# Complex-state attention: the state kept at every second frame, with the drives of a pair summed on TensorE

## The chip, the cores and the metric

The kernel runs as one program on all 8 cores of a Trainium2 chip. Each core takes one of the 8 sequences; the cores exchange nothing. The metric is the device time of the slowest core, in microseconds (us), as a median over runs. The engines are named PE (TensorE), DVE (VectorE), ACT (ScalarE), POOL (GpSimd) and SP (SyncE, which only issues DMAs here).

## What is computed

The reference is an audio tower: a tokenizer, a complex-state attention, a mixture of experts, a state-space block, three more layer pairs. The change touches the complex-state attention of layer 0 alone. Cut to what matters:

```
q, k, v = projections of the layer-normed x, (367 frames, 8 heads, 32)
kv[l]   = k[l, i] * v[l, j]                          # 32 x 32 lanes a head
ph      = phazor / |phazor| * exp(-|phazor|)         # complex, one per lane
conv[l] = sum over m <= l of  ph^(l-m) * phazor_init * kv[m]
state[l] = conv[l] + last_conv_init * ph^(l+1)
out[l, h, j] = sum over i of q[l, i] * Re(state[l][i, j])
out = out @ wout_w.T + wout_b
```

With ph = r * e^(i*theta), the kernel turns the state back by theta at each frame. What is left is a recurrence with the real decay r, s[l] = r * s[l-1] + drive[l], one for the real and one for the imaginary part. "Turning" multiplies the parts by the tables of cosine and sine and adds them, which gives the real part.

## The kernel before, in words

There are 8 heads of 32 x 32 lanes, 1024 a head: 8 tiles (TILES) of 128 lanes, each tile with 4 columns j (PER_TILE) by 32 rows i. The 367 frames are cut into 8 spans (SPANS) of 46 (SPAN). A step n is one span of one head, n = 8h + c; there are 64. The turn tables start anew at each span, so one table of 46 frames serves all spans of a head, and a "carry" (L813) moves the last state of a span to the next. Each row of a scan is 2 first terms (TERMS) and 46 frames, 8 tiles of it in a line, with decays 0, 1, 1 at its head, so that one scan serves 8 recurrences.

What each engine does in a step, in the program order of that engine:

- POOL: drive(h, c), L704: u times the drive table, real and imaginary, 736 elements, into the SBUF buffer state. There is one such buffer for each of two heads, with 8 spans each, so drive(n) waits only for z_ready of 15 steps before, and for u of its whole head. For the next pair of heads POOL also builds turn and drive tables: small levels at the start of an even head (L115 to L124), the sums of level 16 at c = 6, those of level 32 at c = 1 of the odd head, and at the end of the odd head the drive sums (L151) and the carries (L156 to L159).
- DVE: for n in order: two scans (L807), real and imaginary, out of SBUF into two PSUM banks; turn(n) (L778), 736 elements, back into state; the carry (L813); make_u(n + LEAD) (L771), with LEAD = 12, while there is such a u; with_q(n - 1) (L787), the z of the step before.
- PE: for n in order: fill_v(n + LEAD + 1) (L511), v spread over lanes; add_parts(n) (L520), which waits for turned n + 1 and for q_done n, and sums real and imaginary turned parts by two products with the identity (128 x 128, 368 columns); then, by c, k and q of later heads (L482, L488), v rows (L494, L501, L504), and sum_rows (L535), 128 x 32 products in four column tiles that sum z over i.
- ACT: copies of k, q and v out of PSUM, the decays of a head into a PSUM bank (L626), and products for the tables, tile by tile (L130, L145).

LEAD lets u run 12 steps ahead of the scans. One bank, V_BANK, holds v for one u at a time, and one bank, Z_BANK, holds the summed parts for one z at a time.

The stage before it, tokenize, builds on POOL the tables of the first 8 tiles and ends with a barrier of all engines; DVE builds those of the next 8 at the start of the attention. SP issues its weight loads in tokenize, and those of the next layer at the start of the attention.

## Time and profile before

| | |
|---|---|
| median of 3 runs | 701.66 us (699.42 to 716.8) |
| the profiled execution's own time | 700.08 us |
| its span, on the slowest core (core 3) | 698.3 us |
| spans of the cores | 694.7 to 698.3 us |
| busy over the span | PE 514.4 (74%), DVE 530.0 (76%), ACT 306.9 (44%), POOL 238.4 (34%) |
| the attention, first scan to last z | 44.3 to 280.2 |

Rows of the trace give times from the span's start. "Idle before" names whose event ended the wait. A matmul with fp32 operands leaves two records, so a count of 4 is two products. Matmuls are pipelined: a duration in the timeline reaches from the first start to a modelled end.

### The profile page before, as it was taken

To read this page: it belongs to the slowest core of one execution; us is meant where nothing else is said; L and a number is where in the kernel's file an instruction comes from. 1 tells how busy PE (TensorE), PEld (TensorE's weight loads), DVE (VectorE), ACT (ScalarE), POOL (GpSimd) and SP (SyncE) were. 2 spreads that over 40 slices of the span, in tenths; PEclk is the share of its full clock that TensorE was granted. 3 is DMA by queue.
4 is the path that set the end of the run, shared out by engine and by line. 5 is a ranking of instruction groups with operands and counts; after the bars stand their busy time and mean duration, and the time that the engine had idled before them with its cause. 6 is when DMAs were issued, how large, how long until landed. Compare 5 with 4: busy or idle time off the path is not lost. (4 is left out here: it accounts for less than half of the span.)

```text
span 698.3 us, 7479 instructions; the slowest of 8 cores (694.7 to 698.3 us)
## 1 busy us (share of the span) xinstructions
PE 514.4 (74%) x2298; PEld 283.4 (41%) x2298; DVE 530.0 (76%) x977; ACT 306.9 (44%) x678; POOL 238.4 (34%) x261
## 2 busy tenths in 40 slices
PE   6767667775666767897277778998898366667997
PEld 3523223232222222554033335786644211126776
DVE  6679999999999998474999996578252799943311
ACT  4355544443540000435456552542114498875441
POOL 5796693685745420100366660121200000000000
PEclk9879999999997868999579999999669755559999
DMA  5300000000000000560000000000420000000000
GB/s 125 115 9 0 0 0 1 0 1 1 0 1 0 0 0 1 147 239 0 0 2 0 1 0 1 2 0 1 131 112 1 0 1 0 1 0 1 1 1 11
DMA packets 8122, 15.90 MB, mean 23 GB/s; under 512 B 3889, under 2 KB 6674, under 8 KB 7314
## 3 DMA queue, kind: packets, MB, share of 16 engines
q1 hardware_dynamic: 8082, 15.42, 7.0%
q8 instruction: 18, 0.29, 0.2%
q14 instruction: 22, 0.18, 0.1%
HBM read 15.23 MB, written 0.19 MB: 22 GB/s over the span
## 5 line engine op out<-in xcount | busy, mean ns | idle before, releaser
L520 PE MATMUL ps<-phz_state,ident 128*128 128x368 f32 x256 | 109.7, 556 | 21.1 <-DVE phz_z L787 20.1
L704 POOL TENSOR_TENSOR phz_state<-phz_u,phz_drive 128x736 f32<-128x736 f32 x64 | 101.3, 1611 | 44.7 <-DVE phz_u L771 41.6
L807 DVE TENSOR_TENSOR_SCAN ps<-ps,phz_state 128x384 f32<-128x384 f32 x128 | 115.3, 946 | 0.1
L520 PEld LDWEIGHTS ps<-phz_state,ident 128*128 128x128 f32 x256 | 49.3, 213 | 60.6 <-issue 32.9
L1795 PE MATMUL ps<-wave_wav,wave_pick 128*32 128x367 f32 x256 | 42.8, 819 | 33.8 <-ACT wave_wav L1818 33.8
L511 PE MATMUL ps<-phz_v_parts,phz_to_lanes 96*128 96x367 bf16 x64 | 21.5, 350 | 56.5 <-DVE phz_u L771 56.5
L1144 POOL TENSOR_TENSOR ssm_h<-ssm_u,ssm_b_lane 128x734 f32<-128x734 f32 x32 | 51.7, 1618 | 31.5 <-DVE ssm_hc L1210 17.5
L778 DVE TENSOR_TENSOR phz_state<-ps,phz_turn 128x736 f32<-128x736 f32 x64 | 59.1, 924 | 2.2
L1218 DVE TENSOR_TENSOR_SCAN ssm_h<-ps,ssm_h 128x734 f32<-128x734 f32 x32 | 53.7, 1677 | 1.6 <-POOL ssm_h L1144 1.1
L1077 PE MATMUL ps<-ssm_hc,ident 128*128 128x367 f32 x128 | 46.7, 489 | 0.0
L1304 PEld LDWEIGHTS ps<-moe_w,moe_hid 128*128 128x128 f32 x384 | 45.2, 192 | 3.8 <-issue 0.5
L1304 PE MATMUL ps<-moe_w,moe_hid 128*128 128x128 f32 x384 | 45.4, 275 | 0.3 <-DVE moe_acc L1456 0.3
L1907 POOL MEMSET win_mask<- 128x256 f32 x1 | 0.3, 311 | 126.6 <-issue 126.6
L1294 PE MATMUL ps<-normed,moe_w 128*128 128x367 f32 x128 | 42.6, 476 | 0.5 <-DVE normed L402 0.5
L130 ACT ACTIVATE phz_prod<-phz_turn 128x32 f32<-128x32 f32 (+1 forms) x192 | 41.5, 308 | 2.2 <-POOL phz_turn L124 2.1
L1347 ACT ACTIVATE moe_hid<-ps,moe_b 128x367 f32<-128x367 f32 x64 | 33.6, 564 | 19.2 <-PE ps L1294 18.2
L511 PEld LDWEIGHTS ps<-phz_v_parts,phz_to_lanes 96*128 96x128 bf16 x64 | 6.1, 99 | 87.4 <-DVE phz_u L771 75.6
L771 DVE SCALAR_TENSOR_TENSOR phz_u<-ps,phz_vb,phz_k_rep 128x367 f32<-128x367 f32 x64 | 37.2, 591 | 4.2 <-PE ps L511 4.2
L1812 ACT ACTIVATE wave_wav<-wave_idx,wave_minus_pi 128x2208 f32<-128x2208 int32 x16 | 34.2, 2135 | 6.0 <-DVE wave_idx L1872 6.0
L787 DVE TENSOR_TENSOR phz_z<-ps,phz_q_rep 128x368 f32<-128x368 f32 x64 | 34.0, 532 | 3.3 <-PE ps L520 3.3
L1795 PEld LDWEIGHTS ps<-wave_wav,wave_pick 128*32 128x32 f32 x256 | 9.6, 159 | 65.9 <-ACT wave_wav L1818 42.5
L608 ACT CAST phz_v_parts<-ps 32x367 bf16<-32x367 f32 x24 | 10.9, 456 | 54.8 <-PE ps L504 47.3
(427 smaller groups left out, 977.0 us busy)
## 6 DMA issues: line engine op xcount, KB each, us to landing
moe_w<-in_moe_w SPq DMA_DIRECT2D x4, 2048.0 KB
moe_w<-in_moe_w SPq DMA_DIRECT2D x2, 1024.0 KB, 6.8
phz_wk<-in_wk_w SPq DMA_DIRECT2D x1, 512.0 KB
phz_wq<-in_wq_w SPq DMA_DIRECT2D x1, 512.0 KB
moe_gamma<-in_moe_gamma SPq DMA_DIRECT2D x1, 512.0 KB
moe_b<-in_moe_b SPq DMA_DIRECT2D x1, 512.0 KB
tok_w<-in_tok_kernel SPq DMA_DIRECT2D x1, 256.0 KB, 3.5
ssm_w_in<-in_ssm_w_in SPq DMA_DIRECT2D x1, 256.0 KB, 2.7
```

The source lines that it names most:

```text
L130: ins = self.nc.scalar.activation(self.products(c, m)[:, :, tile, :], self.turn[:, :, tile, 0:m], ACT.Copy, scale=self.turn[:, c, tile, n ...
L520: ins = nc.tensor.matmul(g.ps[:, Z_BANK, 0:TILES * SPAN].rearrange("p (a c) -> p a c", c=SPAN), g.ident[:, :], state[h % 2][:, part, c, :, ...
L704: ins = nc.gpsimd.tensor_tensor(state[h % 2][:, :, c, :, TERMS:], u[h % 2][:, :, c * SPAN:(c + 1) * SPAN].unsqueeze(1).broadcast_to(shape) ...
L771: stt(u[h % 2][:, t, 0:FRAMES], g.ps[:, v_bank(n), 0:FRAMES], g.vbias[:, n:n + 1], k_rep[h % 2][:, :], ALU.add, ALU.mult).then_inc(u_done, 1)
L778: tt(state[h % 2][:, :, c, :, TERMS:], scanned_state()[:, :, :, TERMS:], g.turn_tab[pair % TABLES][:, :, side * TILES:(side + 1) * TILES, ...
L807: nc.vector.tensor_tensor_scan(g.ps[:, STATE_BANK + part, 0:SCANNED], decays(h), mine, 0.0, ALU.mult, ALU.add).then_inc(scanned, 1)
L1077: ins = nc.tensor.matmul(g.ps[:, Y_BANKS[k], 0:FRAMES], g.ident[:, :], hc[st % RING][:, k, :], start=(st == 0), stop=(st == states - 1))
L1144: nc.gpsimd.tensor_tensor(h[st % 4][:, :, :], u[:, :, :], b_lane[st % RING][:, :].unsqueeze(1).broadcast_to([DIM, parts, FRAMES]), ALU.mul ...
L1218: nc.vector.tensor_tensor_scan(flat, d_a[st % sides], flat, 0.0, ALU.mult, ALU.add).then_inc(scanned, 1)
L1294: nc.tensor.matmul(g.ps[:, k, 0:FRAMES], w.w1[:, e, k * DIM:(k + 1) * DIM], x[:, 0:FRAMES], start=True, stop=True).then_inc(up_ready, 1)
L1304: ins = nc.tensor.matmul(out, hid[e % 2][:, k, c * DIM:(c + 1) * DIM], w.w2[:, e, k, :], start=(k == 0), stop=(k == inner - 1))
L1795: ins = nc.tensor.matmul(g.ps[group * rows:(group + 1) * rows, SUM_BANK, 0:FRAMES], g.wave_pick[:, part, n * rows:(n + 1) * rows], wav[b % ...
```

## The change

1. The scan keeps the state at every second frame. PE sums the drives of a pair of frames: add_blocks(n), two products with the identity whose moving operand takes every second frame, 2 x 8 x 23 = 368 columns each, into a PSUM bank (two banks, by n % 2). Drives of a span lie in SBUF, now in two buffers (by n % 2). The drive table carries the factor r^2 at the first frame of a pair, 1 at the second.
2. One scan of 2 x 8 x 25 = 400 elements, in place in that bank, takes the place of two of 384. Its decays are r^2, and lie in SBUF.
3. turn(n) reads each block state twice (an operand with step 0), and its table carries a factor r at the second frame (late_turns).
4. The drives of a frame itself, and of the frame ahead of it in the pair, are kept out of the state: near_keys multiplies q by k on POOL, once a head; sum_same and sum_last sum it on PE; DVE multiplies by v; two products a group of four heads add it ahead of the projection.
5. add_parts sums the turned parts in 64-row quadrants: 8 products of 64 x 64, 184 columns each, of which those of the upper four tiles cross the halves and go to a second bank. A copy of row_pick with its halves swapped (crossed_pick) makes up for it.
6. In PE's loop add_parts(n) comes first, then add_blocks(n + 2), then fill_v(n + LEAD + 1).

The diff, cut to its core:

```diff
     def drive_products_by_tile(self, tiles):
         for tile in tiles:
             for c in range(2):
-                at = self.mine.start + tile
-                ins = self.nc.scalar.activation(self.products(c, SPAN)[:, :, tile, :], self.turn[:, :, tile, :], ACT.Copy,
-                                                scale=self.g.init[:, c, at:at + 1])
+                for p in range(STRIDE):
+                    at = self.mine.start + tile
+                    ins = self.nc.scalar.activation(self.in_block(self.products(c, SPAN), p)[:, :, tile, :],
+                                                    self.in_block(self.turn, p)[:, :, tile, :], ACT.Copy,
+                                                    scale=self.g.starts[:, c, p, at:at + 1])
...
             tables.turns(done)
-            pool.wait_ge(params_loaded, 48)
+            done(tables.carries())
+            pool.wait_ge(decays_ready, 1)
+            done(tables.late_turns())
             tables.drives(done)
-
-            pool.wait_ge(decays_ready, 1)
-            tables.carries()
...
+            def add_blocks(n):
+
+                pe.wait_ge(drive_done, n + 1)
+                wait_from(pe, turned, n - 1)
+                wait_from(pe, carry_step, n)
+                for p in range(STRIDE):
+                    ins = nc.tensor.matmul(rows_of(BLOCK_BANKS[n % 2])[:, :, :, TERMS:], g.ident[:, :],
+                                           driven[n % 2][:, :, :, p:SPAN:STRIDE], start=(p == 0), stop=(p == STRIDE - 1))
+                ins.then_inc(paired, 1)
+
             def add_parts(n):
+
                 h, c = divmod(n, SPANS)
                 pe.wait_ge(turned, n + 1)
                 wait_from(pe, q_done, n)
                 for part in range(2):
-                    ins = nc.tensor.matmul(g.ps[:, Z_BANK, 0:TILES * SPAN].rearrange("p (a c) -> p a c", c=SPAN),
-                                           g.ident[:, :], state[h % 2][:, part, c, :, TERMS:],
-                                           start=(part == 0), stop=(part == 1))
+                    for crossed in range(2):
+                        tiles = slice(crossed * TILES // 2, (crossed + 1) * TILES // 2)
+                        out = g.ps[:, CROSSED_BANK if crossed else Z_BANK, 0:TILES // 2 * SPAN]
+                        for side in range(2):
+                            rows = slice(side * HALF, (side + 1) * HALF)
+                            to = 1 - side if crossed else side
+                            ins = nc.tensor.matmul(out[to * HALF:(to + 1) * HALF, :].rearrange("p (a c) -> p a c", c=SPAN), g.ident[rows, rows],
+                                                   back[n % 2][rows, part, tiles, :], start=(part == 0), stop=(part == 1))
                 ins.then_inc(z_ready, 1)
...
             for n in range(steps):
                 h, c = divmod(n, SPANS)
+                add_parts(n)
+                if n + 2 < steps:
+                    add_blocks(n + 2)
                 if n + LEAD + 1 < LANE_TILES:
                     fill_v(n + LEAD + 1)
-                add_parts(n)
+                if c == 1 and h % HEAD_GROUP == 0:
+                    fill_v_rep(h // HEAD_GROUP)
+                if c == 4:
+                    sum_same(h)
+                if c == 6 and h % HEAD_GROUP == HEAD_GROUP - 1:
+                    sum_last(h // HEAD_GROUP)
...
-                wait_from(pool, z_ready, n - 2 * SPANS + 1)
+                wait_from(pool, paired, n - 1)
                 shape = [DIM, 2, TILES, SPAN]
-                ins = nc.gpsimd.tensor_tensor(
-                    state[h % 2][:, :, c, :, TERMS:],
+                nc.gpsimd.tensor_tensor(
+                    driven[n % 2][:, :, :, :],
                     u[h % 2][:, :, c * SPAN:(c + 1) * SPAN].unsqueeze(1).broadcast_to(shape),
-                    g.drive_tab[pair % TABLES][:, :, side * TILES:(side + 1) * TILES, :], ALU.mult)
-                if c == 0:
-
-                    ins = nc.gpsimd.tensor_copy(state[h % 2][:, :, 0, :, 0:TERMS],
-                                                g.first_terms[:, :, h * TILES:(h + 1) * TILES, :])
-                ins.then_inc(drive_done, 1)
+                    g.drive_tab[pair % TABLES][:, :, side * TILES:(side + 1) * TILES, :], ALU.mult).then_inc(drive_done, 1)
...
+            def near_keys(h):
+
+                pool.wait_ge(k_read, h + 1)
+                pool.wait_ge(q_read, h + 1)
+                wait_from(pool, same_summed, h)
+                wait_from(pool, last_summed, h // HEAD_GROUP)
+                q, k = q_rep[h % 2], k_rep[h % 2]
+                nc.gpsimd.tensor_tensor(last_k[:, h % HEAD_GROUP, :], q[:, 1:FRAMES:STRIDE], k[:, 0:FRAMES - 1:STRIDE], ALU.mult)
+                nc.gpsimd.tensor_tensor(same_k[:, :], q[:, 0:FRAMES], k[:, :], ALU.mult).then_inc(same_done, 1)
...
-                            tables.level_sums(n).then_inc(levels_ready, 1)
+                            ins = tables.level_sums(n)
+                            if n == LARGE_LEVELS[-1]:
+                                done(ins)
+                                done(tables.carries())
+                                ins = tables.late_turns()
+                            ins.then_inc(levels_ready, 1)
                     drive(h, c)
+                    if c == 0 and h == 0:
+                        near_weights()
+                    if c == 1:
+                        near_keys(h)
...
             def turn(n):
                 h, c = divmod(n, SPANS)
                 pair, side = divmod(h, 2)
-                dve.wait_ge(scanned, 2 * (n + 1))
-                tt(state[h % 2][:, :, c, :, TERMS:], scanned_state()[:, :, :, TERMS:], g.turn_tab[pair % TABLES][:, :, side * TILES:(side + 1) * TILES, :], ALU.mult).then_inc(turned, 1)
+                dve.wait_ge(scanned, n + 1)
+                wait_from(dve, z_ready, n - 1)
+                blocks = rows_of(BLOCK_BANKS[n % 2])[:, :, :, TERMS - 1:ROW - 1].unsqueeze(4).broadcast_to([DIM, 2, TILES, BLOCKS, STRIDE])
+                tt(back[n % 2][:, :, :, :].rearrange("p k a (m q) -> p k a m q", q=STRIDE), blocks,
+                   g.turn_tab[pair % TABLES][:, :, side * TILES:(side + 1) * TILES, :].rearrange("p k a (m q) -> p k a m q", q=STRIDE),
+                   ALU.mult).then_inc(turned, 1)
...
-                for part in range(2):
-                    mine = state[h % 2][:, part, c, :, :].rearrange("p a c -> p (a c)")
-                    nc.vector.tensor_tensor_scan(g.ps[:, STATE_BANK + part, 0:SCANNED], decays(h), mine, 0.0, ALU.mult, ALU.add
-                                                 ).then_inc(scanned, 1)
+                nc.vector.tensor_tensor_scan(g.ps[:, BLOCK_BANKS[n % 2], 0:SCANNED], decays[h % 2][:, :, :].rearrange("p a c -> p (a c)"),
+                                             g.ps[:, BLOCK_BANKS[n % 2], 0:SCANNED], 0.0, ALU.mult, ALU.add).then_inc(scanned, 1)
                 turn(n)
                 if c + 1 < SPANS:
 
-                    ends = scanned_state()[:, :, :, TERMS + SPAN - 1].rearrange("p i a -> p a i")
+                    dve.wait_ge(paired, n + 2)
```

near_weights, once in the whole stage, makes the weights of the near terms on POOL. Eleven loads of 0.1 to 128 KB follow the early ones on SP (crossed_pick, a second layout of the output weights, eight pieces of the v bias). On DVE first_of copies the first terms of a head into the bank where the carry did nothing before.

## Rows read from the trace of the kernel before

**Rows 1.** Windows: stage and a bare stretch; length, engines' busy us, clock, DMA share, GB/s.
```profile
44.30:280.20 235.90, 161.09 (x518) 68.81 (x518) 230.32 (x364) 82.32 (x321) 130.62 (x133) 0.90 0.00 1
222.00:228.00 6.00, 5.50 (x9) 2.47 (x10) 5.93 (x10) 0.00 (x0) 0.00 (x0) 0.50 0.00 1
```

**Rows 2.** Waits in 44 to 280: engine, line, releaser; us in total, times, longest.
```profile
POOL phz_state L704 <- DVE phz_u L771: 41.6, 4, 16.9
```

**Rows 3.** Timeline of one step, 210 to 216: start, us, engine, line, operation [idle before].
```profile
211.14 1.80 DVE L807 TENSOR_TENSOR_SCAN ps<-ps,phz_state 128x384 f32<-128x384 f32 x2
...
211.37 1.48 PE L520 MATMUL ps<-phz_state,ident 128*128 128x368 f32 x4 [0.21 <-DVE phz_z L787]
...
212.98 0.92 DVE L778 TENSOR_TENSOR phz_state<-ps,phz_turn 128x736 f32<-128x736 f32 x1
213.82 0.18 DVE L813 TENSOR_TENSOR phz_state<-ps,phz_carry 128x32 f32<-128x32 f32 x1
213.92 0.59 DVE L771 SCALAR_TENSOR_TENSOR phz_u<-ps,phz_vb,phz_k_rep 128x367 f32<-128x367 f32 x1
214.43 0.53 DVE L787 TENSOR_TENSOR phz_z<-ps,phz_q_rep 128x368 f32<-128x368 f32 x1
...
214.87 1.80 DVE L807 TENSOR_TENSOR_SCAN ps<-ps,phz_state 128x384 f32<-128x384 f32 x2
...
215.10 1.48 PE L520 MATMUL ps<-phz_state,ident 128*128 128x368 f32 x4 [0.21 <-DVE phz_z L787]
```

**Rows 4.** Groups: the scan (min/median/max ns, first to last start), product, drive, table product.
```profile
L807 DVE TENSOR_TENSOR_SCAN ps<-ps,phz_state x128: 934/946/965, 44.3 to 275.6; 128x384 f32<-128x384 f32 x128
...
L520 PE MATMUL ps<-phz_state,ident 128*128 128x368 f32 x256 | 109.7, 556 | 21.1 <-DVE phz_z L787 20.1
L704 POOL TENSOR_TENSOR phz_state<-phz_u,phz_drive 128x736 f32<-128x736 f32 x64 | 101.3, 1611 | 44.7 <-DVE phz_u L771 41.6
...
L145 ACT ACTIVATE phz_prod<-phz_turn,phz_init 128x92 f32<-128x92 f32 x96 | 25.8, 358 | 0.2
```

**Rows 5.** Timeline, PE: full products, column tiles, and a full product behind column tiles.
```profile
163.00 1.48 PE L520 MATMUL ps<-phz_state,ident 128*128 128x368 f32 x4 [0.21 <-DVE phz_z L787]
164.31 0.78 PE L501 MATMUL ps<-normed,phz_wv 128*96 128x367 f32 x2
...
263.83 1.45 PE L535 MATMUL ps<-phz_z,phz_row_pick 128*32 128x367 f32 x8
...
265.21 2.59 PE L520 MATMUL ps<-phz_state,ident 128*128 128x368 f32 x4
...
269.93 0.82 PE L535 MATMUL ps<-phz_z,phz_row_pick 128*32 128x367 f32 x8
...
279.50 0.52 PE L535 MATMUL ps<-phz_z,phz_row_pick 128*32 128x92 f32 x16
```

**Rows 6.** Timeline of one step without u, at the lower clock.
```profile
249.78 0.53 DVE L787 TENSOR_TENSOR phz_z<-ps,phz_q_rep 128x368 f32<-128x368 f32 x1
...
250.46 2.79 PE L520 MATMUL ps<-phz_state,ident 128*128 128x368 f32 x4 [1.65 <-DVE phz_z L787]
...
253.29 0.54 DVE L787 TENSOR_TENSOR phz_z<-ps,phz_q_rep 128x368 f32<-128x368 f32 x1 [0.20 <-PE ps L520]
```

**Rows 7.** Timeline, POOL: first drive sums, and first drive behind the next small tables.
```profile
81.07 3.44 POOL L151 TENSOR_TENSOR phz_drive<-phz_prod 128x736 f32<-128x736 f32 x2 [5.40 <-ACT phz_prod L145]
...
91.75 1.61 POOL L704 TENSOR_TENSOR phz_state<-phz_u,phz_drive 128x736 f32<-128x736 f32 x1
```

**Rows 8.** Timeline: entry into the stage (POOL, PE) and SP's last early loads.
```profile
25.58 0.20 POOL L159 TENSOR_TENSOR phz_carry<-phz_turn,phz_neg_r 128x8 f32<-128x8 f32 x1
...
40.50 1.60 POOL L704 TENSOR_TENSOR phz_state<-phz_u,phz_drive 128x736 f32<-128x736 f32 x1
...
26.11 0.83 PE L494 MATMUL ps<-normed,phz_wv 128*96 128x367 f32 x2 [0.88 <-PEq L181]
...
9.79 2.83 SPq L88 DMA_DIRECT2D phz_wout<-in_wout_w  x4
```

More of the change, by code:

```diff
@@ L39 @@
 TERMS = 2
+STRIDE = 2
+BLOCKS = SPAN // STRIDE
 HEAD_GROUP = DIM // WIDTH
+PHZ_LOADS, NEAR_LOADS = 13, 11
 class Steps:
@@ L132, in level_products_by_tile, with in_block, late_turns @@
         return ins
+    def in_block(self, table, p):
+        return table[:, :, :, p:SPAN:STRIDE]
+    def late_turns(self):
+        late = self.in_block(self.turn, 1)
+        return self.eng.tensor_tensor(late, late, self.g.r[:, self.mine].unsqueeze(1).unsqueeze(3)
+                                      .broadcast_to([DIM, 2, self.count, BLOCKS]), ALU.mult)
     def drive_products(self):
         for c in range(2):
-            ins = self.eng.tensor_tensor(
-                self.products(c, SPAN), self.turn,
-                self.g.init[:, c, self.mine].unsqueeze(1).unsqueeze(3).broadcast_to([DIM, 2, self.count, SPAN]), ALU.mult)
+            for p in range(STRIDE):
+                ins = self.eng.tensor_tensor(
+                    self.in_block(self.products(c, SPAN), p), self.in_block(self.turn, p),
+                    self.g.starts[:, c, p, self.mine].unsqueeze(1).unsqueeze(3)
+                    .broadcast_to([DIM, 2, self.count, BLOCKS]), ALU.mult)
         return ins
@@ L437, in v_bank, with rows_of @@
         return FIRST_V_BANKS[n % 2] if n < LEAD else V_BANK
-    def decays(h):
-        return g.ps[:, DECAY_BANKS[h % 2], 0:SCANNED]
-    def scanned_state():
-        return g.ps[:, STATE_BANK:STATE_BANK + 2, 0:SCANNED].rearrange("p k (a c) -> p k a c", a=TILES)
+    def rows_of(bank):
+        return g.ps[:, bank, 0:SCANNED].rearrange("p (k a c) -> p k a c", k=2, c=ROW)
     with ExitStack() as ctx:
@@ L452, in phazor_attention @@
         u = [s.sb(f"u{p}", [DIM, TILES, SPANNED]) for p in range(2)]
-        state = [s.sb(f"state{p}", [DIM, 2, SPANS, TILES, TERMS + SPAN]) for p in range(2)]
-        second_prod = [state[1][:, :, c, :, TERMS:] for c in range(2)]
+        driven = [s.sb(f"driven{p}", [DIM, 2, TILES, SPAN]) for p in range(2)]
+        back = [s.sb(f"back{p}", [DIM, 2, TILES, SPAN]) for p in range(2)]
+        decays = [s.sb(f"decays{p}", [DIM, 2 * TILES, ROW]) for p in range(2)]
+        second_prod = back
+        same_k = s.sb("same_k", [DIM, FRAMES])
+        last_k = s.sb("last_k", [DIM, HEAD_GROUP, ODD])
+        near_c = s.sb("near_c", [DIM, STRIDE, LANE_TILES, PER_TILE])
+        near_re, near_im = (s.sb(n, [DIM, LANE_TILES]) for n in ("near_re", "near_im"))
+        v_rep = s.sb("v_rep", [DIM, FRAMES])
+        near_same = s.sb("near_same", [DIM, 2, FRAMES])
+        near_last = s.sb("near_last", [DIM, 2, ODD])
         z = [s.sb(f"z{p}", [DIM, TILES, SPANNED]) for p in range(2)]
@@ new lines, in sum_last @@
+            def sum_last(group):
+                pe.wait_ge(same_out, group + 1)
+                for k in range(HEAD_GROUP):
+                    h = group * HEAD_GROUP + k
+                    ins = nc.tensor.matmul(g.ps[k * WIDTH:(k + 1) * WIDTH, NEAR_BANK, 0:ODD],
+                                           near_c[:, 1, h * TILES:(h + 1) * TILES, :].rearrange("p t a -> p (t a)"),
+                                           last_k[:, k, :], start=True, stop=True)
+                ins.then_inc(last_summed, 1)
@@ L593, in _ @@
             sum_rows(HEADS - 1, by_column, slice(three_quarters, FRAMES))
+            pe.wait_ge(last_out, 2)
+            for group in range(2):
+                nc.tensor.matmul(g.ps[:, KQ_BANK, 0:FRAMES], g.wout_rows[:, group, :], near_same[:, group, :],
+                                 start=(group == 0), stop=False)
+                nc.tensor.matmul(g.ps[:, KQ_BANK, 1:FRAMES:STRIDE], g.wout_rows[:, group, :], near_last[:, group, :],
+                                 start=False, stop=False)
             pe.wait_ge(out_copied, 2)
@@ L745, in _ @@
                     tables.drive_sum(0)
-                    tables.drive_sum(1)
-                    done(tables.carries())
+                    done(tables.drive_sum(1))
         @block.vector
@@ L760, in _ @@
             second = TurnTables(nc, g, 0, slice(TILES, PAIR), nc.vector, second_prod)
-            second.turns(Steps(dve, second_step))
-            second.carries().then_inc(second_turned, 1)
+            second_done = Steps(dve, second_step)
+            second.turns(second_done)
+            second_done(second.carries())
+            second.late_turns().then_inc(second_turned, 1)
             def make_u(n):
@@ L2042, in audio_tower @@
                 (g.obias[:, :], "wout_b"))] + [(g.wout[column * WIDTH:(column + 1) * WIDTH, :, :], rows, g.phz_loaded)
-                                              for column, rows in enumerate(column_rows)])
+                                              for column, rows in enumerate(column_rows)]
+                     + [(dst, src, g.near_loaded) for dst, src in near])
             phazor_attention(nc, g, moe0_loads)
```

139 lines of the change are left out of this document (106 added, 33 removed).

## The prediction

> **What bounds the kernel now.** I read the windows first [rows 1]: the complex-state attention takes 235.9 us of the span, and in it DVE is busy 230.3, PE 161.1, POOL 130.6, ACT 82.3. The waits [rows 2] say that POOL stood still for DVE's u. So DVE's program order is the bound. The timeline of one step [rows 3] gives the spacing of its instructions, start to start: the two scans take 211.14 to 212.98, 1.84; the turn to 213.82, 0.84; the carry 0.10; u 0.51; z 0.44. Sum 3.73 us, and the next pair of scans starts at 214.87, 3.73 after 211.14. 52 of the 64 steps have a u, the last 12 have none and take 3.73 - 0.51 = 3.22. 52 x 3.73 + 12 x 3.22 = 232.6, so 3.3 of the 235.9 is something else, mostly steps at the end in which z waited for PE at the lower clock [rows 6].
>
> **DVE's side of the change.** One scan of 16 x 25 = 400 elements stands for two of 384. A scan is 0.946 [rows 4]; 400/384 of it is 0.985, and a start of the turn 0.04 behind its end gives 1.02 for 1.84. The turn still writes 736 elements (0.84), each block state read twice. That both operands' places change (state in PSUM, decays in SBUF) is not in the trace: 384 elements in 946 ns is 2.46 ns each where the turn needs 1.25, so the scan's own recurrence sets its rate, and I take no change; it has 0.6 us of cover below. DVE alone: 1.02 + 0.84 + 0.10 + 0.51 + 0.44 = 2.91, and 2.40 without u. That would be 0.82 x 64 = 52 us less. I don't believe that it arrives, because of PE.
>
> **PE's loop.** add_parts(n) still waits for z(n-1), the last thing in DVE's step n. Behind it PE now has add_blocks(n+2) and only then fill_v, which was ahead of it before. DVE's carry of step n+1 waits for add_blocks(n+2), and its u waits for that fill_v. So this is a closed ring: z, add_parts, add_blocks, fill_v, u, z. Link by link, from the end of a z:
> - z ends 214.96, PE's product starts 215.10 [rows 3]: 0.14.
> - add_parts: 8 products of 64 x 64 x 184, 16 records, since each fp32 product leaves two. Four records of 368 columns take 1.48 to the end, and the next product starts 1.31 after the first [rows 5], so a record of 368 streams for about 0.308 and one of 184 for 0.154. Whether four quadrants run at once is not in the trace; the nearest row is the row picks: 8 records of 367 columns in four column tiles take 0.82, not 8 x 0.308 = 2.46 [rows 5], so four ran side by side (two rounds, 0.62, and a fill of 0.2). 16 records of 92 take 0.52 [rows 5], so issue is no limit. Bounds: 4 rounds of 0.154 = 0.62 (all four), 1.23 (two at once), 2.46 (one by one). I take 0.62, as four tiles did run together.
> - From column tiles back to the full array: 8 tile records at the lower clock start 263.83, the full product 265.21 [rows 5]: 1.38 against two rounds of 0.62 x 2 = 1.23. So 0.15; bounds 0 and 0.2.
> - add_blocks: 4 records as add_parts had, 1.31 to the next start, 1.48 to the end. Its moving data has stride 2, which no row shows: bounds 1.31 (no cost) and 2.5 (half rate). I take 1.31, the duration of the nearest row, the same count of columns.
> - fill_v 0.33, then DVE 0.04 behind the end as z in [rows 6] (253.25 to 253.29), u 0.51, z 0.53 [rows 3].
>
> Sum: 0.14 + 0.62 + 0.15 + 1.31 + 0.33 + 0.04 + 0.51 + 0.53 = **3.63 us**, against 3.73 now. Without u the carry closes it: 0.14 + 0.62 + 0.15 + 1.48 + 0.04 + 0.10 + 0.53 = 3.06 against 3.22. The ring was there before too, with slack: in [rows 6] it is z 249.78, product 250.46 to 253.25, z 253.29, 3.51 at half clock, more than 3.22. Now it binds always, and DVE's 0.82 turns into a wait of about 0.6 ahead of the carry and u.
> 52 x 0.10 = 5.2 less; 12 x 0.16 = 1.9 less, and the last two steps have no add_blocks and fall to about 2.40, 1.3 less. Together **-8.4**.
>
> **The clock.** The stage has 0.90 granted on the mean, and 0.50 in a bare stretch of it [rows 1], which is 20% of its time at 1.2 instead of 2.4 GHz, in stretches where PE streams little: a bare step has 1.23 + 0.15 of 3.73. It cost only part of the 3.3, as PE had slack. Now 0.62 + 1.23 + 0.15 of 3.63 streams, so I expect it less, 5% of the stage; but each such step pays the second half of its PE links, about 2.0. 12 us at 5.6 a step is 2 steps, 4.3, instead of 3.3: **+1.0**. Bounds: nothing (-3.3) and 20% (8.4 steps, 17, so +14).
>
> **PE's other work** starts behind fill_v, at 2.22 + 0.24, and has until 3.77: 1.3 us. A full product of 367 columns is 2 x 0.308 and some 0.08, 0.7; k, q, or v rows with a bf16 part (0.95) fit; q with four picks (0.7 + 0.77) and sum_same with four picks (0.69 + 0.77) are 0.1 to 0.2 over, once a head each, and sum_same has no cover in the last head. **+2.5**. sum_last and v_rep fit. near_same's and near_last's products on DVE (4 x 0.44) fall in its wait.
>
> **POOL.** The drive keeps its 736 elements, 1.61 [rows 4], and first terms go to DVE in the carry's place. New: near_keys, 184 + 367 elements a head, by the drive's 2.19 ns each 1.2; near_weights once, some 2.6 (five small steps and two of 256 elements); late_turns 1.6 a pair. By sum POOL has room: 130.6 [rows 1] + 8 x 1.2 + 2.6 + 3 x 1.6 is 148 of 230. But its buffers shrink from 16 steps to 2: drive(n) waits for add_blocks(n-2). It ran ahead to hide its tables; now it can't. The longest block stands between heads 1 and 2, drive sums to the last small level, 81.07 to 91.75 [rows 7], 10.68, less the four carries that move away (0.2 each as in [rows 8]): 9.85; the same between 3 and 4. Timed from the z that starts PE's iteration 8h-5: add_blocks(8h-3) ends at 2.43, drive 1.6, block 9.85, drive 1.6: 15.5. PE wants it at 3 x 3.63 + 0.91 = 11.8. Stall 3.7, twice: **+7.4**. Bounds 0 and 12. Between 5 and 6 only sums (3.4 [rows 7]) stand there: 9.1, in time. Level 32 in an odd head (two sums under 0.8, carries 0.8, late_turns 1.6: 4.0) stands between drives 0 and 1, and 4.0 + 1.2 of near_keys fits the same lead.
> ACT: 96 products of 92 elements become 192 of 46. One takes 25.8 / 96 = 0.27 [rows 4]; half-size ones cost between half of that and all: 0 to 26 more on 82 busy of 236. I take 20, hidden: they are due at POOL's block, 4 steps later. If late they show in q's fill, which waits for ACT's k.
>
> **Entry and end.** POOL's tokenizer tables end at 25.78 and PE starts the stage at 26.11 [rows 8]; POOL is the last there. late_turns of 8 tiles (368 elements, half of 1.72 [rows 7]) and a few waits come ahead: 1.2 (bounds 0 and 2). The first scan starts at 44.3 [rows 4]. Drive 0, now 40.50 to 42.1 [rows 8], comes 1.2 later, its blocks need 1.5 more, to 44.9, so the first scan slips by 1. near_weights (2.6) stands ahead of drive 1, which so ends near 47.5 and its blocks 49; near_keys (1.2) ahead of drive 2, to 50.3, its blocks near 52, and the second carry behind them near 52.5. Now that carry ends near 44.3 + 3.3 (the first steps have no z) + 2.8 = 50.2. So **+2.5** in all (bounds 1 and 6). The 11 small loads follow the wout loads, issued up to 12.6 [rows 8], at 0.5 to 0.7 each: SP is done by 20 and stands until 26, and PE wants them at 45; no cost, and late they would hold PE's first add_parts. At the end 8 records of near products (1.8) stand ahead of the projection while ACT copies (0.5), less 0.6 from a shorter last add_parts and some start-up: **+0.5**.
>
> **Sum.** -8.4 + 1.0 + 2.5 + 7.4 + 2.5 + 0.5 = +5.5. The profiled execution is 700.08 (span 698.3 and 1.8 around it), 1.6 below the median of 701.66: 705.6, say **706**.
>
> **Rivals.**
> - Two quadrants at a time. Each output bank is written by two row groups (rows 0 to 63 and 64 to 127) that follow each other. If they exclude one another, add_parts is 1.23, the ring 4.25, 0.61 x 64 = 39 more; POOL's stalls shrink by 2 each: 706 + 39 - 4 = 741, slower. It decides as soon as add_parts takes more than 0.72. For it: no row shows row groups. Against: the column tiles ran four abreast.
> The Trainium skill states this very rule in "TensorEngine Tiling (Array Packing)", Gotcha 1: PSUM Pressure: different row tiles can't use one PSUM bank at the same time; by it the time would be 741. In "TensorE: Matmul & The Clock Gate", Part 3, 16 tiles of rows and columns together gave 10.6 times; by that four quadrants do run together. No row here decides between the two.
> - DVE stays the bound, 2.91 a step: 52 less, POOL's stalls 6 each and the other terms as above give 666. It needs PE's add_parts and add_blocks inside 1.86, where they sum to 2.4; only my reading of the order could be wrong.
> - Clock: the ring at half clock for 20% of the stage: 13 more than the term above, 719. For it: the 20% now. Against: PE streams half as much again.
> - Stride-2 moving data at half rate: 1.2 x 64 = 77 more, less the stalls, 776.
> - A ring of 3.48 (no switch cost) takes 9.6 off, no POOL stall 7.4: 689.
>
> **Chances.** The forecast's case, 693 to 714, 0.50; two quadrants 0.17; clock 0.12; stride, or POOL and ACT later than I hold, 0.08; the short ring 0.08; DVE bound 0.05. A measurement of this kernel can tell about 2% (14 us) from no change. Faster 0.13, same 0.50, slower 0.37. Range 689 to 744: it leaves out DVE bound, the stride case and halves of their neighbours.
>
> **What would show it.** In the new trace: one scan of about 985 ns; steps of 3.6 with DVE idle 0.5 to 0.7 ahead of carry and u, released by PE; add_parts' 16 records in about 0.8 (1.4 if two at once); add_blocks 1.5; POOL ending its block between heads 1 and 2 with PE waiting some 4 us for a drive; a granted clock above 0.9. Steps of 2.9 with DVE over 95% busy would make it wrong, and so would steps over 4.

## The result, and the profile after

The changed kernel takes 722.96 us (median of 10 runs), the kernel before 700.54 beside it (10 runs). The ratio is 1.0313, with a 95% interval of 1.0284 to 1.0341: slower by 3.1%, where 706 and "no change" had been forecast. 723 lies inside the range of 689 to 744, but in its upper half, and the sum had most of it wrong. The profiled execution took 725.09, 25.0 more than the one before. In some executions the cores of one die show a lower granted clock and take longer: the ratios leave these out, the medians do not, and where a profile below shows it, cores of the other die are read.

The page of the kernel after, its busy times and then groups (columns as in [rows 4], idle before and releaser behind the last bar):

```profile
span 723.3 us, 9857 instructions; the slowest of 8 cores (714.9 to 723.3 us)
...
PE 563.6 (78%) x3366; PEld 318.6 (44%) x3366; DVE 490.2 (68%) x928; ACT 327.1 (45%) x776; POOL 259.9 (36%) x283
...
L803 POOL TENSOR_TENSOR phz_driven<-phz_u,phz_drive 128x736 f32<-128x736 f32 x64 | 103.2, 1616 | 94.0 <-PE ps L550 93.2
L550 PE MATMUL ps<-phz_driven,ident 128*128 128x368 f32 x256 | 105.9, 537 | 3.0 <-POOL phz_driven L803 3.0
L566 PE MATMUL ps<-phz_back,ident 64*64 64x184 f32 x1024 | 56.0, 333 | 46.5 <-DVE phz_z L929 45.9
...
L952 DVE TENSOR_TENSOR_SCAN ps<-phz_decays,ps 128x400 f32<-128x400 f32 x64 | 63.0, 984 | 0.1
```

The windows, the attention from its first scan to its last z, and 3.4 us of head 4 behind a wait (columns as in [rows 1]):

```profile
203.20:206.60 3.40, 3.40 (x13) 1.21 (x14) 1.91 (x4) 0.00 (x0) 1.12 (x1) 0.57 0.00 0
...
47.00:301.30 254.30, 205.02 (x1573) 101.80 (x1573) 189.00 (x311) 100.41 (x410) 148.51 (x146) 0.95 0.00 1
```

Against [rows 1] DVE is busy for 41.3 us less, as meant (230.3 to 189.0), and the stage lasts 18.4 longer (235.9 to 254.3). The mean clock of the stage rose (0.90 to 0.95), so the mean doesn't explain it; where the clock falls it costs more than before, as the steps below show. The waits of the slowest core (core 2) in the stage say where DVE's gain is (us in total, times, longest):

```profile
POOL phz_driven L803 <- PE ps L550: 93.2, 45, 5.3
...
PE ps L566 <- DVE phz_z L929: 45.9, 45, 2.8
DVE ps L959 <- PE ps L550: 43.9, 55, 2.6
...
DVE ps L936 <- PE ps L550: 10.2, 8, 4.0
DVE phz_u L898 <- POOL phz_driven L803: 9.3, 6, 1.5
```

In [rows 2] POOL waited for u. Now PE waits for DVE's z, DVE for PE's add_blocks, and POOL for the same add_blocks: a ring, closed in every step. One step of the timeline, DVE and PE:

```profile
214.46 0.53 DVE L929 TENSOR_TENSOR phz_z<-ps,phz_q_rep 128x368 f32<-128x368 f32 x1
214.91 0.98 DVE L952 TENSOR_TENSOR_SCAN ps<-phz_decays,ps 128x400 f32<-128x400 f32 x1
...
215.14 0.85 PE L566 MATMUL ps<-phz_back,ident 64*64 64x184 f32 x16 [1.23 <-DVE phz_z L929]
...
215.93 1.56 PE L550 MATMUL ps<-phz_driven,ident 128*128 128x368 f32 x4
215.93 0.92 DVE L907 TENSOR_TENSOR phz_back<-ps,phz_turn 128x736 f32<-128x736 f32 x1
...
217.33 0.32 PE L540 MATMUL ps<-phz_v_parts,phz_to_lanes 96*128 96x367 bf16 x1
...
217.53 0.20 DVE L959 TENSOR_TENSOR ps<-ps,phz_carry 128x32 f32<-128x32 f32 x1 [0.67 <-PE ps L550]
...
217.69 0.60 DVE L898 SCALAR_TENSOR_TENSOR phz_u<-ps,phz_vb,phz_k_rep 128x367 f32<-128x367 f32 x1
...
218.20 0.53 DVE L929 TENSOR_TENSOR phz_z<-ps,phz_q_rep 128x368 f32<-128x368 f32 x1
```

From z to z it is 3.74, against 3.73 in [rows 3]: z to product 0.68, add_parts 0.79, add_blocks 1.40, fill_v and the start of u 0.36, u 0.51. Steps without u take 3.17 (3.22 before). Beyond the ring itself, the loss is in single steps that are longer than it. The first kind is span 4 of each of heads 0 to 5 (5.32 once, 5.39 five times); here DVE's u stands for POOL's drive:

```profile
232.55 0.20 DVE L959 TENSOR_TENSOR ps<-ps,phz_carry 128x32 f32<-128x32 f32 x1 [0.74 <-PE ps L550]
232.59 1.61 POOL L803 TENSOR_TENSOR phz_driven<-phz_u,phz_drive 128x736 f32<-128x736 f32 x1 [2.18 <-PE ps L550]
...
234.29 0.60 DVE L898 SCALAR_TENSOR_TENSOR phz_u<-ps,phz_vb,phz_k_rep 128x367 f32<-128x367 f32 x1 [1.54 <-POOL phz_driven L803]
...
235.48 0.85 PE L566 MATMUL ps<-phz_back,ident 64*64 64x184 f32 x16 [2.82 <-DVE phz_z L929]
```

The second is the change from head 1 to 2, where POOL's block of tables makes the drive late; this is the forecast stall. The last two lines are core 7's, the others core 2's:

```profile
107.19 3.17 POOL L803 TENSOR_TENSOR phz_driven<-phz_u,phz_drive 128x736 f32<-128x736 f32 x2
...
108.84 2.82 PE L550 MATMUL ps<-phz_driven,ident 128*128 128x368 f32 x4 [1.95 <-POOL phz_driven L803]
...
111.70 0.20 DVE L936 COPY ps<-phz_first_terms 128x32 f32<-128x32 f32 x1 [3.96 <-PE ps L550]
...
108.85 1.56 PE L550 MATMUL ps<-phz_driven,ident 128*128 128x368 f32 x4 [1.95 <-POOL phz_driven L803]
...
110.45 0.20 DVE L936 COPY ps<-phz_first_terms 128x32 f32<-128x32 f32 x1 [2.69 <-PE ps L550]
```

PE waits 1.95 for the drive on both cores. On core 7 that is all, and the step takes 5.76, 2.0 over the ring.

The third kind follows such waits: the granted clock falls. In head 4 it is 0.57 from 203.2 to 206.6, 1.2 GHz in most of it, after PE had stood still for 2.20 us; add_blocks takes 2.27 there instead of 1.56. Steps of this kind follow the waits of heads 0, 2, 3 and 4. A fifth fall comes behind the wait for the drive between heads 1 and 2, and it is the longest:

```profile
202.28 0.85 PE L566 MATMUL ps<-phz_back,ident 64*64 64x184 f32 x16 [2.20 <-DVE phz_z L929]
203.06 2.27 PE L550 MATMUL ps<-phz_driven,ident 128*128 128x368 f32 x4
...
108.10:118.40 10.30, 8.33 (x28) 4.06 (x28) 3.87 (x8) 7.01 (x31) 6.21 (x6) 0.50 0.00 0
...
114.64 2.82 PE L550 MATMUL ps<-phz_driven,ident 128*128 128x368 f32 x4
```

So core 2 takes 7.17 and then 5.80 for the two steps at this change of heads, 5.5 over the ring: 2.0 is the wait, as on core 7, and 3.5 is the lower clock.

### The profile page after: what moved, and what is told of

Read it like the earlier page. It is cut to its first block and busy times, and to the rows that moved or that the text cites. A ratio compares the mean times of both kernels' runs of the same rounds, so it can differ in the third digit from the quotient of the medians.

```text
span 723.3 us, 9857 instructions; the slowest of 8 cores (714.9 to 723.3 us)
## 1 busy us (share of the span) xinstructions
PE 563.6 (78%) x3366; PEld 318.6 (44%) x3366; DVE 490.2 (68%) x928; ACT 327.1 (45%) x776; POOL 259.9 (36%) x283
## 5 line engine op out<-in xcount | busy, mean ns | idle before, releaser
L803 POOL TENSOR_TENSOR phz_driven<-phz_u,phz_drive 128x736 f32<-128x736 f32 x64 | 103.2, 1616 | 94.0 <-PE ps L550 93.2
L550 PE MATMUL ps<-phz_driven,ident 128*128 128x368 f32 x256 | 105.9, 537 | 3.0 <-POOL phz_driven L803 3.0
L566 PE MATMUL ps<-phz_back,ident 64*64 64x184 f32 x1024 | 56.0, 333 | 46.5 <-DVE phz_z L929 45.9
L566 PEld LDWEIGHTS ps<-phz_back,ident 64*64 64x64 f32 x1024 | 35.3, 135 | 79.5 <-issue 78.3
L952 DVE TENSOR_TENSOR_SCAN ps<-phz_decays,ps 128x400 f32<-128x400 f32 x64 | 63.0, 984 | 0.1
L550 PEld LDWEIGHTS ps<-phz_driven,ident 128*128 128x128 f32 x256 | 45.4, 197 | 39.6 <-issue 18.7
L907 DVE TENSOR_TENSOR phz_back<-ps,phz_turn 128x736 f32<-128x736 f32 x64 | 59.1, 924 | 2.2
L898 DVE SCALAR_TENSOR_TENSOR phz_u<-ps,phz_vb,phz_k_rep 128x367 f32<-128x367 f32 x64 | 37.7, 598 | 14.1 <-POOL phz_driven L803 9.3
L160 ACT ACTIVATE phz_prod<-phz_turn,phz_starts 128x46 f32<-128x46 f32 x192 | 44.4, 326 | 0.2
L959 DVE TENSOR_TENSOR ps<-ps,phz_carry 128x32 f32<-128x32 f32 x56 | 11.1, 199 | 43.9 <-PE ps L550 43.9
```

What stands on the lines that cost most here:

```text
L160: ins = self.nc.scalar.activation(self.in_block(self.products(c, SPAN), p)[:, :, tile, :], self.in_block(self.turn, p)[:, :, tile, :], ACT ...
L550: ins = nc.tensor.matmul(rows_of(BLOCK_BANKS[n % 2])[:, :, :, TERMS:], g.ident[:, :], driven[n % 2][:, :, :, p:SPAN:STRIDE], start=(p == 0 ...
L566: ins = nc.tensor.matmul(out[to * HALF:(to + 1) * HALF, :].rearrange("p (a c) -> p a c", c=SPAN), g.ident[rows, rows], back[n % 2][rows, p ...
L803: nc.gpsimd.tensor_tensor(driven[n % 2][:, :, :, :], u[h % 2][:, :, c * SPAN:(c + 1) * SPAN].unsqueeze(1).broadcast_to(shape), g.drive_tab ...
L907: tt(back[n % 2][:, :, :, :].rearrange("p k a (m q) -> p k a m q", q=STRIDE), blocks, g.turn_tab[pair % TABLES][:, :, side * TILES:(side + ...
L952: nc.vector.tensor_tensor_scan(g.ps[:, BLOCK_BANKS[n % 2], 0:SCANNED], decays[h % 2][:, :, :].rearrange("p a c -> p (a c)"), g.ps[:, BLOCK ...
```

## The experiments

**a1_u3: a third buffer for u.** Theory: DVE's make_u writes the u of head h+2 at span 4 of head h, over the buffer of head h, and its old wait for the last drive of head h now costs something since drives are held back to two steps ahead. A third buffer (its pad zeroed as the others') lets u be written at once; drives stay two ahead.

```diff
-        u = [s.sb(f"u{p}", [DIM, TILES, SPANNED]) for p in range(2)]
+        u = [s.sb(f"u{p}", [DIM, TILES, SPANNED]) for p in range(3)]
...
-                    wait_from(dve, drive_done, (h - 1) * SPANS)
+                    wait_from(dve, drive_done, (h - 2) * SPANS)
```

> A third u buffer, so that u of head h waits for the drives of head h-3 and not of head h-2. Theory (missed wait): in the changed kernel u of a head's first tile, made at span 4, waits for the last drive of that same head, which the two drive buffers hold back; six steps take 5.39 instead of 3.74 us, and the lower clock that follows some of them costs some 6 more. Without it: span-4 steps at 3.74 to 3.8, 10 to 16 us less, 706 to 712. Rival (PE's near-term product together with the row picks makes span 4 long): those steps stay at 5.4 and the time at 722.

725.74 us (5 runs), ratio 1.0326 (1.0254 to 1.0398), where 706 to 712 was expected: no gain. The cause of the wait is shown all the same: span 4 takes 3.8 in head 0 and 3.9 in heads 1 to 5, and no step at the lower clock follows it. But the stall of the head change grew, and came a second time between heads 3 and 4 (a step of 8.84). Core 4, between heads 1 and 2, and in the last line between heads 3 and 4:

```profile
106.99 2.82 PE L550 MATMUL ps<-phz_driven,ident 128*128 128x368 f32 x4 [3.46 <-POOL phz_driven L803]
...
109.85 0.20 DVE L937 COPY ps<-phz_first_terms 128x32 f32<-128x32 f32 x1 [5.46 <-PE ps L550]
...
115.63 0.20 DVE L960 TENSOR_TENSOR ps<-ps,phz_carry 128x32 f32<-128x32 f32 x1 [2.57 <-PE ps L550]
...
174.02 2.82 PE L550 MATMUL ps<-phz_driven,ident 128*128 128x368 f32 x4 [3.43 <-POOL phz_driven L803]
```

PE's wait for the drive grew from 1.95 to 3.46, by what u had waited (1.54); the rest of these long steps is the lower clock (add_blocks 2.82). What u doesn't wait for, POOL's block is late by: the two waits stand in one another's shadow. Cores 4 to 7 took 711.6 to 714.5, after's 716.3 to 720.0, so some 5 are gained in the profile; the timed runs don't show it.

**a2_deep4: four drive buffers** instead of two, everything else as in the change.

```diff
-        driven = [s.sb(f"driven{p}", [DIM, 2, TILES, SPAN]) for p in range(2)]
+        driven = [s.sb(f"driven{p}", [DIM, 2, TILES, SPAN]) for p in range(4)]
...
-                wait_from(pool, paired, n - 1)
+                wait_from(pool, paired, n - 3)
```

> Four drive buffers instead of two, so POOL may run four steps ahead. Theory (the loss of POOL's lead is the cost behind both the span-4 wait and the stall between heads 1 and 2): both go, 10 us and 5.5 us, and part of the time at the lower clock: 16 to 22 less, 700 to 706. Rival (only the table block matters, the span-4 wait has another cause): 5 less, 717.

713.03 us (6 runs; the kernel before 703.50 beside it), with too few comparable runs for a ratio. Cores 4 to 7 of the profile took 698.3 to 701.2, 18 less than after's. Normal steps are 3.74, span 4 is 3.9, nothing stalls at the head changes, and no step is at the lower clock. So both kinds of long step, and the lower clock behind them, come from one thing: POOL's lead of two.

**a3_full: add_parts on the full array**, 4 records of 368 columns as before, in place of 16 of 184 in quadrants. As nothing crosses the halves then, z reads the one bank and all its sums over i use row_pick, as before the change.

```diff
...
-                        out = g.ps[:, CROSSED_BANK if crossed else Z_BANK, 0:TILES // 2 * SPAN]
...
-                            ins = nc.tensor.matmul(out[to * HALF:(to + 1) * HALF, :].rearrange("p (a c) -> p a c", c=SPAN), g.ident[rows, rows],
-                                                   back[n % 2][rows, part, tiles, :], start=(part == 0), stop=(part == 1))
+                    ins = nc.tensor.matmul(g.ps[:, Z_BANK, 0:TILES * SPAN].rearrange("p (a c) -> p a c", c=SPAN),
+                                           g.ident[:, :], back[n % 2][:, part, :, :], start=(part == 0), stop=(part == 1))
...
```

> The sum of turned parts by full-array products into one bank as before, everything else as changed. Theory (a ring z, add_parts, add_blocks, fill_v, u, z sets the step, and four quadrants run at once, 16 records in 0.62 plus fill): add_parts grows from 0.79 to 1.31 up to the next product, the step from 3.74 to 4.25, 64 x 0.52 = 33 more: 750 to 756. Rival (DVE sets the step, or the quadrants bring nothing): 722 within 4.

759.5 us (4 runs, 753.72 to 811.53), with too few comparable runs for a ratio. Steps are 4.16, without u 3.60. Core 4:

```profile
201.76 1.48 PE L560 MATMUL ps<-phz_back,ident 128*128 128x368 f32 x4
203.07 1.46 PE L550 MATMUL ps<-phz_driven,ident 128*128 128x368 f32 x4
204.37 0.32 PE L540 MATMUL ps<-phz_v_parts,phz_to_lanes 96*128 96x367 bf16 x1
204.53 0.78 PE L517 MATMUL ps<-normed,phz_wq 128*128 128x367 f32 x2
```

A link of the ring that grows by 0.52 (0.79 to 1.31) shows in the step as 0.42: the other 0.10 comes back in add_blocks, 1.30 behind a full product (203.07 to 204.37) and 1.40 behind quadrants (215.93 to 217.33). The quadrants are worth 0.42 a step, 27 us over 64, where 33 was expected, and PE's loop does set the step.

**a4_dve_slack: one more product on DVE in each step**, of 256 elements, behind the turn.

```diff
                 turn(n)
+                tt(spare[n % 2][:, 0:256], g.normed[:, 0:256], g.normed[:, 0:256], ALU.mult)
```

> One more DVE product of 256 elements (0.36 us from start to start) between turn and carry in each step; it computes nothing that is used. Theory (DVE waits 0.67 us ahead of the carry for add_blocks, so it has that much slack): the wait shrinks to 0.3 and the time stays within 3 us of 722. Rival (DVE is the bound as it was before): 64 x 0.36 = 23 more, 745.

733.75 us (4 runs, 729.3 to 776.5), ratio 1.0407 (1.0329 to 1.0485), an interval that overlaps the change's own (1.0284 to 1.0341). The time was expected within 3 us of 722, and that missed: what the timed runs have more is not explained. Steps stay at 3.74 (core 2: scans at 216.94 and 220.68):

```profile
218.80 0.42 DVE L956 TENSOR_TENSOR phz_spare<-normed 128x256 f32<-128x256 f32 x1
219.56 0.20 DVE L961 TENSOR_TENSOR ps<-ps,phz_carry 128x32 f32<-128x32 f32 x1 [0.33 <-PE ps L551]
```

The wait shrank from 0.67 to 0.33 and took the product in. The profile's cores are 2.4 longer on the mean (720.5 against 718.1), where 64 times its 0.36 in a step that DVE bounds would be 23. DVE has slack in the ring, about as much as it waits.

**b1_early_v_deep4: fill_v back ahead of add_parts**, its place before the change, with four drive buffers. u then doesn't wait for PE; only the carry does.

```diff
...
+                if n + LEAD + 1 < LANE_TILES:
+                    fill_v(n + LEAD + 1)
                 add_parts(n)
...
-                if n + LEAD + 1 < LANE_TILES:
-                    fill_v(n + LEAD + 1)
```

> Four drive buffers, and fill_v ahead of add_parts again as in the kernel before, so that it leaves the ring. Theory: the ring is then 0.14 + 0.79 + 1.56 + 0.04 + 0.10 + 0.51 + 0.53 = 3.67 a step, closed by the carry, for 3.74 with four drive buffers alone: 52 x 0.07 = 4 less than that kernel. Rival (the move of fill_v behind add_blocks is what cost DVE's gain): the step falls towards DVE's own 2.9, 40 less.

707.78 us, ratio 1.0087 (1.0055 to 1.0119); steps 3.67 and 3.68, as expected; that they are 0.07 shorter doesn't show in the time, which is that of d1 below (1.0077). u and z still stand between the carry and add_parts, so it's nearly the same ring, and DVE's gain doesn't come back.

**b2_z_first_deep4: DVE makes z before u**, with four drive buffers. add_parts waits for z alone, so u leaves the ring.

```diff
-                if n + LEAD < LANE_TILES:
-                    make_u(n + LEAD)
                 if n:
                     with_q(n - 1)
+                if n + LEAD < LANE_TILES:
+                    make_u(n + LEAD)
```

> Four drive buffers, and on DVE z(n-1) ahead of u(n+12), so that u leaves the ring. Theory (the ring z, add_parts, add_blocks, then u and z, sets the step): the step closes as the steps without u do, 3.17 for 3.74, in 52 steps 29 less than with four drive buffers alone; PE's other work, in a shadow of 0.9 instead of 1.3, gives some 7 back: 20 to 29 less, some 22 below the kernel before. Rival (PE's whole load or POOL's sets the step at 3.7): no change. Rival (DVE bound, 2.9): 40 less.

692.2 us (690.87 to 693.0), ratio 0.9875 (0.9856 to 0.9894): 1.25% less than the kernel before, clear of the noise but under the 2% that the forecast counted as a change. It is 14 less than the same lead with u first (d1, 706.29), where 20 to 29 was expected. The stage on core 0, and its span 4 of head 1, in which u now lies behind z:

```profile
49.90:268.00 218.10, 193.84 (x1553) 97.09 (x1557) 184.92 (x310) 100.11 (x410) 148.21 (x145) 1.00 0.00 1
```

```profile
80.84 7.41 ACT L160 ACTIVATE phz_prod<-phz_turn,phz_starts 128x46 f32<-128x46 f32 x32
...
87.16 0.20 DVE L959 TENSOR_TENSOR ps<-ps,phz_carry 128x32 f32<-128x32 f32 x1 [0.16 <-PE ps L550]
87.27 0.53 DVE L929 TENSOR_TENSOR phz_z<-ps,phz_q_rep 128x368 f32<-128x368 f32 x1
87.71 0.59 DVE L898 SCALAR_TENSOR_TENSOR phz_u<-ps,phz_vb,phz_k_rep 128x367 f32<-128x367 f32 x1
88.22 0.98 DVE L952 TENSOR_TENSOR_SCAN ps<-phz_decays,ps 128x400 f32<-128x400 f32 x1
88.27 0.57 ACT L703 ACTIVATE phz_k_rep<-ps,phz_kb 128x367 f32<-128x367 f32 x1
...
88.89 0.88 PE L517 MATMUL ps<-normed,phz_wq 128*128 128x367 f32 x2 [1.61 <-ACT phz_k_rep L703]
...
92.84 0.20 DVE L959 TENSOR_TENSOR ps<-ps,phz_carry 128x32 f32<-128x32 f32 x1 [2.68 <-PE ps L550]
```

Most steps are 3.17 with u as without, the stage 218.1 at a granted clock of 1.00. PE's other work, which u had covered, now shows in steps of 3.3 to 3.8. What else is over is in view too: in odd heads PE's q product waits for ACT's k, which stands behind 7.4 us of table products (L160), and this step takes 5.68.

**b3_z_first_deep6_u3** adds six drive buffers and three of u to it.

> z(n-1) ahead of u on DVE, six drive buffers and three u buffers. Theory: with steps of 3.2 POOL's lead of four is 13 us, just enough for its block of 9.9 and two drives, so more lead brings 0 to 4 more over z first with four buffers. Rival (POOL or the wait for drives binds the shorter steps): 8 or more.

691.93 us, 0.9872 (0.9851 to 0.9893), the same as b2: four buffers give the whole lead back.

**b4_z_first** has z before u alone, with the change's two buffers.

> The changed kernel with z(n-1) ahead of u on DVE alone, two drive buffers. Theory (ring and loss of POOL's lead are separate costs): steps of 3.17 where nothing waits for POOL, but the stalls between heads 1 and 2 and between 3 and 4 grow to 5 or more each, as POOL's block meets shorter steps, and the wait at span 4 stays in part: 20 to 26 less than the changed kernel, 697 to 703. Rival (POOL's lead is all that matters): no change, 722.

706.3 us, 1.008 (1.0064 to 1.0096), where 697 to 703 was expected. In one set of runs on one chip, two buffers cost 14.1 against b2; with the slower ring it is 16.5 (d1 below). Between heads 1 and 2 PE waits 4.20 for the drive, since a faster ring gives POOL's block less time; that step takes 8.86 and the next, at the lower clock, 5.07.

**c1_k_first, c2_k_first_early_blocks, c3_k_first_deep4** try to take the 5.68 of b2 away. ACT reads k ahead of the table products; c1 and c2 have b3's buffers, c3 b2's, and c2 also issues add_blocks(0) ahead of the entry's last fill_v.

```diff
-                if builds and side:
-                    table_products(pair + 1, 2, 1)
                 if h + 2 < HEADS:
                     read_k(h + 2)
+                if builds and side:
+                    table_products(pair + 1, 2, 1)
```

> z first, six drive buffers, three u buffers, and on ACT the copy of k ahead of the second half of the drive products in an odd head. Theory: in the run without this change the odd heads' span-4 steps took 5.65, 5.69 and 6.15 us instead of 3.8, because PE's q product waits for ACT's k, which stood behind 7.4 us of table products; with k ahead these steps fall to 3.8 and the time by 6, to 686. Rival (the products come 3 us later, POOL's drive sums with them, and POOL then binds): 692, with the wait moved to spans 7 and 0.

> As the one before, and PE's first add_blocks ahead of its last fill_v of the lead-in. Theory: the first drive is ready some 2 us before PE takes it, as PE stands in a fill_v that waits for DVE's u; moved ahead, the first scan starts 1 to 1.5 earlier and the time falls by 1 to 1.5 more. Rival (the second drive, behind the near weights on POOL, sets the first carry): no change.

> z first, k ahead on ACT, four drive buffers, two u buffers. Theory: POOL's block between heads now starts some 3 us later, and a lead of four steps (12.7 us) no longer holds it: stalls of 1 to 4 us at two boundaries, 2 to 8 more than with six buffers. Rival (four are enough): within 1 of it.

697.16 (0.9954, 0.9939 to 0.9968), 697.77 (0.9961, 0.994 to 0.9982) and 698.44 us (0.9964, 0.9942 to 0.9986): each behind b2 and b3 (0.9875 and 0.9872) by 0.8% or more of the kernel before. The 686 expected of c1 didn't come. Span 4 falls to 3.81, but the products now come later, and POOL with them (waits and timeline of c1, core 7):

```profile
POOL phz_drive L167 <- ACT phz_prod L160: 30.1, 3, 10.9
```

```profile
103.30 2.04 PE L550 MATMUL ps<-phz_driven,ident 128*128 128x368 f32 x4 [2.45 <-POOL phz_driven L803]
```

More drive buffers (c1 against c3) and the earlier add_blocks (c2 against c1) make no difference that these intervals can tell. ACT's place for the table products is good where it was.

**d1_deep6_u3: the whole lead back in the change's own order**: six drive buffers, three of u, u before z. It tells what the lost lead costs in timed runs, for which a2 has no ratio.

> Six drive buffers and three u buffers, the order of DVE and PE as in the changed kernel: all of POOL's lead given back, nothing else. Theory (ring 3.74 a step, the rest of the changed kernel's loss is lead, and the entry some 3 to 4): every step 3.74 or less but for span 4 at 3.9, ratio to the kernel before 1.005 to 1.015, some 705 to 711. Rival (the two-buffer waits are only part of the loss and another remains): 1.02 or more.

706.29 us (12 runs), 1.0077 (1.0051 to 1.0103). Waits of core 4, where DVE's remaining wait is the ring's and u's is gone:

```profile
DVE ps L960 <- PE ps L550: 37.9, 56, 1.1
```

So of the change's 3.1%, 2.4% (16.5 us) is POOL's lost lead. The parts are measured on different chips, each beside the kernel before; by the two intervals 16.5 is good to some 3 us. 0.8% (5.4 us) is what is left with all buffers: the ring gives nothing, and the entry costs as much, as the first scan starts 5.4 later on the mean of the cores (41.7 before, 47.1 here). With z before u the same buffers give 0.9872.

Not tried: DVE reading one half of the sums while PE writes the other. Whether that shortens the ring stays open.

## Why the prediction was wrong

Forecast and measured terms, in us. The 64 scan starts of the slowest core are split into 52 x 3.74 + 12 x 3.17 = 232.5 and what single steps have over that. What the lower clock costs inside POOL's stall (3.5) is in the row of the clock.

| term | forecast | measured |
|---|---|---|
| the ring, 64 steps | -7.1 | -0.1 |
| lower clock and the last two steps | -0.3 | +6.2 |
| PE's other work | +2.5 | +1.9 |
| POOL's block, heads 1 to 2 and 3 to 4 | +7.4 | +2.4 |
| DVE's u waiting for a drive | 0 | +8.9 |
| entry | +2.5 | +1.5 |
| end | +0.5 | +1.2 |
| sum | +5.5 | +22.0 |

The end of the attention with its first operation behind it moved by 22.3 (282.9 to 305.2), of which the rows leave 0.3 open, and 2.7 more of the profiled execution lie behind it, where nothing was changed.

- **The step that failed is the one on POOL.** It said that "its buffers shrink from 16 steps to 2" and then followed only POOL's own tables. The busy time that it added up was right (148 us forecast, 148.5 measured); what it left out is who else waits for a drive. Drives signal to one more waiter: make_u waits for drive_done before it overwrites a u, a line that the diff doesn't touch. With a lead of 16 the drive had long been done; with a lead of 2 the last drive of head h starts when the carry of span 4 does (232.59 beside 232.55), and u comes 1.6 later, the length of one drive [rows 4]. Six steps of 5.32 or 5.39 where a1 and a2 have 3.8 to 3.9 are 8.9 us, put at nothing in the sum, and the forecast's own rows had the price.
- **The clock.** The forecast gave 5% of the stage, 12 us, to 1.2 GHz, at a cost of 4.3. On the slowest core it was 10% (a mean of 0.95), in five falls that cost 9.3, since each falls on the ring. Four (steps of 4.77; 5.23; 5.55; 4.60 and 4.53 against 3.74, less 0.2 in shorter steps beside them) cost 5.8 and came behind the wait that had not been foreseen; with it gone (a1, a2) they are gone. The fifth cost 3.5 and came behind the foreseen stall. Seven of the eight cores had 10 to 14 us at the lower clock, the forecast's share.
- **The ring** was the right bound, and DVE's saving did turn into a wait of 0.67 ahead of the carry. Its size was 0.10 short: add_blocks behind quadrants 1.40 instead of 1.31, add_parts 0.79 instead of 0.77. As the whole forecast gain was 0.10 a step, none of it was left (5.2 us), and 0.05 instead of 0.16 in steps without u: 7.0 us in all, the second largest miss of the sum.
- **POOL's stall** was forecast at 3.7 in two places. It took 2.0 between heads 1 and 2 and 0.4 between 3 and 4, since the waits of u had held the ring back. With those gone PE waits 3.46 and 3.43 (a1), so the working was sound for the ring that it assumed. That the term came out 5.0 too high and hid a part of the other misses is luck.
- **Four quadrants, not two.** 16 records of 184 columns, and the next product starts 0.79 behind the first: about 0.8 was said for four at once, 1.4 for two. The rival of 741 falls, and so does the one on stride 2 (add_blocks with stride 2 takes 1.30 in a3, the product of the same columns without stride 1.31). The Trainium skill's "TensorEngine Tiling (Array Packing)", Gotcha 1: PSUM Pressure, says that different row tiles can't use one PSUM bank at the same time. This case's trace doesn't agree for quadrants that write different partitions of a bank: two at a time would take 1.23 by the row for a record [rows 5]. The Trainium skill's "TensorE: Matmul & The Clock Gate", Part 3, has 16 tiles of rows and columns together at 10.6 times the speed. That tiles of both kinds run together agrees with the 0.79 here, where one by one would be 2.46.
- **The scan** took 984 ns where 985 was said, and near terms fit in DVE's wait, except in the last head, where one product made span 5 take 3.80 instead of 3.17.
- **The entry** moved the first scan by 2.7 (44.3 to 47.0), more than the 1 forecast; the first two steps gave 1.2 back. This pair of cores understates it: POOL's tokenizer work starts at 8.3 on the one before and at 6.6 on the one after. On the mean of the eight cores the first scan moves from 41.7 to 46.8, by 5.1, and the stage itself grows by less than on the slowest core. So +2.5 was too little, and the row of +1.5 is partly luck of the pair.

The 0.13 for a faster kernel rested on DVE as the bound or a short ring, and neither came. 0.37 for slower was held by single mishaps, the priced ones of 13 us and more, none of them this one.

## What to carry to other kernels

When a change shortens a buffer ring, list every wait on the semaphores that its producer signals, also in lines that the diff leaves alone, and price each with the producer's own duration. Before a faster engine is credited, close the loop of waits link by link from engine to engine; if it is as long as the old step, look for what stands in it without need. Here that was u ahead of z on DVE: with two lines exchanged and two more buffers the same change goes from 3.1% slower to 1.25% faster. And a wait costs more than its length where the clock falls behind it: here the waits of u and of the one stall took 10.9 us on the slowest core, and the lower clock behind them 9.3.

## What the runs showed of the hardware

- Going from 64-row quadrants to the full array costs twice: 0.79 for add_parts where four at once would stream for 0.62 (an estimate from 0.308 for a record of 368 columns [rows 5]), and 0.10 more in the four records that follow (1.40 against 1.30 in a3).
- Four 64 x 64 quadrants run together, also where two of them write different partitions of one PSUM bank: 16 records of 184 columns in 0.79, where two at a time would be 1.23 (an estimate from the same row).
- A scan in place in PSUM, with 400 elements, takes 984 ns, 2.46 ns each, the same as in [rows 4] with its drives in SBUF.
- The stage's granted clock was 0.90 before [rows 1], 0.95 after and 1.00 in b2. The dip at 203.2 came after PE had stood still for 2.20 us, and the longer wait in head 5 (2.82, up to 235.48) had none behind it. Behind the wait of 1.95 between heads 1 and 2 the clock was 0.50 for some 10 us on core 2, while add_blocks ran at full speed on core 7 (1.56). The same wait did and did not bring a fall.
